# An eight-block transformer on one core: order of work and routing by halves

### What does this kernel compute?

```python
x = x + L0_xattn(ln(x), ctx)   # mLSTM with position embeddings by hop
x = x + L0_ffn(ln(x))          # dense: a shared SwiGLU, and 8 outputs w2[e] of one common hidden layer, top 2 by softmax
x = x + L1_xattn(ln(x), ctx)   # 16 heads of 16, one key/value head made from an argmax over ctx
x = x + L1_ffn(ln(x))          # attention within tokens picked by 8 experts
x = x + L2_xattn(ctx, ln(x))   # softmax attention, 16 heads of 16, biases
x = x + L2_ffn(ln(x))          # 16 experts, top 2, a capacity of 32 tokens per expert and sequence
x = x + L3_xattn(ln(x), ctx)   # softmax attention, 16 heads of 16, biases
x = x + L3_ffn(ln(x))          # 16 SwiGLU experts, top 2, no capacity

# routing of the two blocks with 16 experts
probs = softmax(x @ w_gate); scores, idx = top_k(probs, 2)
```

### Which lines change?

In the dense block, the next sequence's normalization stands ahead of the two hidden products on VectorE. In the attention blocks the prologue takes sequence 2's transposes and queries ahead of the maxima of sequence 0, the statistics of the second half of x stand right after the first transposes instead of behind the split of the maxima, query splits are shared out otherwise between VectorE and GpSimd, and GpSimd fills the value tile's ones behind the second normalization. Routing of the two blocks works on two halves, each with its own bank of logits, counting matmuls included. The last block's results are fetched, added and stored in eight parts, and its wait for the gate weights stands at the first logits. Cut to its core:

```diff
 # phase_ffn0, VectorE, for b in range(B)
                 route(b)
+                if b + 1 < B:
+                    normal(dve, X, work, b + 1, xn, xn_ready)
                 for which in range(2):
                     dve.wait_ge(silu_ready, b * 2 + which + 1)
                     dve.tensor_tensor(hT[:, which, :], gate[:, which, :], PS[:, 3 + 2 * which, :], ALU.mult).then_inc(hidden_ready, 1)
-                if b + 1 < B:
-                    normal(dve, X, work, b + 1, xn, xn_ready)
                 dve.wait_ge(shared_done, b + 1)
 # phase_attention
-                    (1, "kvp"), (1, "ohT"), (1, "mkv")] + [(0, a) for a in MAXIMA[:8]] + [(2, "xT"), (2, "qp")] +
-                   [(0, a) for a in MAXIMA[8:]] + [(0, "nm"), (2, "kvp"), (2, "sc"), (2, "ohT"), (2, "mkv")],
-                2: [(0, "xT"), (0, "qp"), (1, "xT"), (1, "qp")] + [(0, a) for a in MAXIMA[:8]] + [(2, "xT"), (2, "qp")] +
-                   [(0, a) for a in MAXIMA[8:]] + [(0, "nm")]}[min(layer, 2)]
-    Q_BY_VECTOR = 0 if shared_kv else 2
+                    (1, "kvp"), (2, "xT"), (1, "ohT"), (2, "qp"), (1, "mkv")] + [(0, a) for a in MAXIMA[:8]] + [(2, "kvp")] +
+                   [(0, a) for a in MAXIMA[8:]] + [(0, "nm"), (2, "sc"), (2, "ohT"), (2, "mkv")],
+                2: [(0, "xT"), (0, "qp"), (1, "xT"), (1, "qp"), (2, "xT"), (2, "qp")] + [(0, a) for a in MAXIMA] +
+                   [(0, "nm")]}[min(layer, 2)]
+    Q_BY_VECTOR = (1,) if shared_kv else (0, 1)
 # its DMA queue
+            store_q(2)
             stack_max(0)
-            store_q(2)
             stack_q(2)
 # its GpSimd
+            pool.memset(ones[:, :], 1.0).then_inc(ones_ready, 1)
+            pool.wait_ge(ones_ready, 1)
+            pool.wait_ge(xn_ready, 2)
             pool.memset(V[:, :, :, :, HD:VW], 1.0).then_inc(v_ones, 1)
             pool.wait_ge(v_ones, 1)
-            pool.memset(ones[:, :], 1.0).then_inc(ones_ready, 1)
-            pool.wait_ge(ones_ready, 1)
...
 # its VectorE, for b, name in PROLOGUE
                 elif name == "nm":
                     split_max(b)
-                    norm_some(dve, st, X, work, CARRIED * TT, B * TT)
...
                 if name == "xT":
                     wait_filled(dve, b, "xT")
                     normal(dve, X, work, b + 1, xn, xn_ready)
-                if name == "qp" and b < Q_BY_VECTOR:
+                    if b == 0:
+                        norm_some(dve, st, X, work, CARRIED * TT, B * TT)
+                    if b == 2 and shared_kv:
+                        split_q(1)
+                if name == "qp" and not shared_kv and b in Q_BY_VECTOR:
                     split_q(b)
 # routing: route_all becomes route_half, on 8 of the 16 tiles
+def route_half(dve, st, E, half, logits, work, iota, index_of, chosen_of, z_ready, exp_ready, chosen):
+    n = B * TT // 2
+    at = slice(half * n, half * n + n)
+    full = [P, n, E]
+    l, p = lg[:, at, :], ez[:, at, :]
+    st.step(dve.tensor_reduce(mx[:, at], logits, AX.X, ALU.max))
+    st.step(dve.tensor_tensor(l, logits, bc(mx[:, at, None], full), ALU.subtract))
+    dve.tensor_scalar(l, l, -104.0, None, ALU.max).then_inc(z_ready, 1)
+    dve.wait_ge(z_ready, half + 1)
+    for t in range(half * n, half * n + n):
+        last = dve.max(top[:, t, :], lg[:, t, :])
...
+    dve.sem_inc(chosen, 1)
...
 # phase_ffn3 (phase_ffn2 in the same manner, its logits in banks 1 and 6)
-    PARTS = 4
+    PARTS = 8
...
+        lg_ps = [PS[:, 1 - half, 0:HALF * E].rearrange("p (n e) -> p n e", e=E) for half in range(2)]
...
+            def count(half):
+                pe.wait_ge(s["chosen"], half + 1)
+                at = slice(half * HALF, half * HALF + HALF)
                 for ps, with_ in ((before_ps, later_than), (count_ps, all_ones)):
                     for k in range(TOP):
-                        mm = pe.matmul(ps, with_[:, :], oh[:, k, :, :], start=(k == 0), stop=(k == TOP - 1))
+                        mm = pe.matmul(ps[:, at, :], with_[:, :], oh[:, k, at, :], start=(k == 0), stop=(k == TOP - 1))
...
-            dve.wait_ge(s["logits_done"], B)
-            route_all(dve, st, E, lg_ps, rw, iota, s["z_ready"], s["exp_ready"], s["chosen"])
+            for half in range(2):
+                dve.wait_ge(s["logits_done"], (half + 1) * B // 2)
+                route_half(...)
```

More of the change, by code:

```diff
@@ L571, in _ @@
             for b in range(B):
-                if b >= Q_BY_VECTOR:
-                    split_q(b)
                 if shared_kv:
+                    if b not in Q_BY_VECTOR:
+                        split_q(b)
                     stack_shared(b)
-                if layer > 1:
+                else:
+                    if b == 1:
+                        split_q(2)
+                    if b > 2:
+                        split_q(b)
                     values(b)
@@ L796, in take_sums @@
                                ).then_inc(sums_ready[half], 1)
[L798 to L801, removed]
             for b, name in PROLOGUE:
+                if (b, name) == (0, "qp") and layer > 1:
+                    act.wait_ge(bq_loaded, 16)
+                    act.activation(bq[:, :], bq[:, :], ACT.Copy, scale=HD ** -0.5).then_inc(bias_scaled, 1)
+                    act.wait_ge(bias_scaled, 1)
                 if name not in MAXIMA:
@@ L934, in routes_work @@
             sb(f"{tag}_top", [P, n, 8]), sb(f"{tag}_ix", [P, n, 8], U32), sb(f"{tag}_ixf", [P, 2, n]), sb(f"{tag}_oh", [P, 2, n, E]))
-def route_all(dve, st, E, logits, work, iota, z_ready, exp_ready, chosen):
+def route_half(dve, st, E, half, logits, work, iota, index_of, chosen_of, z_ready, exp_ready, chosen):
     lg, mx, ez, rs, top, ix, ixf, oh = work
-    n = B * TT
+    n = B * TT // 2
+    at = slice(half * n, half * n + n)
     full = [P, n, E]
[L942 to L946, removed]
+    l, p = lg[:, at, :], ez[:, at, :]
[4 more added lines that the diff above has]
+    for t in range(half * n, half * n + n):
@@ L947, in route_all @@
         last = dve.max(top[:, t, :], lg[:, t, :])
     st.step(last)
-    for t in range(n):
+    for t in range(half * n, half * n + n):
         last = dve.max_index(ix[:, t, :], top[:, t, :], lg[:, t, :])
     st.step(last)
-    st.step(dve.tensor_copy(ixf[:, :, :], ix[:, :, 0:2].rearrange("p n k -> p k n")))
     for k in range(2):
-        last = dve.tensor_tensor(oh[:, k, :, :], bc(iota[:, None, 0:E], full), bc(ixf[:, k, :, None], full), ALU.is_equal)
+        last = dve.tensor_copy(index_of(k), ix[:, at, k].rearrange("p (t b) -> p t b", t=TT))
@@ L955, in route_all @@
+    st.step(last)
+    of = [P, TT, n // TT, E]
+    for k in range(2):
+        last = dve.tensor_tensor(chosen_of(k), bc(iota[:, None, None, 0:E], of), bc(index_of(k)[:, :, :, None], of), ALU.is_equal)
     st.step(last)
     dve.sem_inc(chosen, 1)
[L957 to L960, removed]
+    dve.wait_ge(exp_ready, half + 1)
@@ L963, in phase_ffn2 @@
+    st.step(dve.tensor_reduce(rs[:, at], p, AX.X, ALU.add))
+    st.step(dve.reciprocal(rs[:, at], rs[:, at]))
+    st.step(dve.tensor_tensor(p, p, bc(rs[:, at, None], full), ALU.mult))
 def phase_ffn2(nc, io, X, C, PS, ident, iota, work, later_than, all_ones, values):
@@ L992, in phase_ffn2 @@
         s = {n: sem(n) for n in names}
-        lg_ps = PS[:, 1, 0:N * E].rearrange("p (n e) -> p n e", e=E)
+        HALF = N // 2
+        BH = B // 2
+        lg_ps = [PS[:, bank, 0:HALF * E].rearrange("p (n e) -> p n e", e=E) for bank in (1, 6)]
         place_ps = PS[:, 0, :].rearrange("p (k n e) -> p k n e", k=TOP, e=E)
@@ L1025, in logits, with places @@
                     for k in range(KD):
-                        mm = pe.matmul(lg_ps[:, t * B + b, :], xT[:, b % 2, k, t * P:(t + 1) * P], wr[:, k, :], start=(k == 0), stop=(k == KD - 1))
+                        mm = pe.matmul(lg_ps[b // BH][:, t * BH + b % BH, :], xT[:, b % 2, k, t * P:(t + 1) * P], wr[:, k, :], start=(k == 0), stop=(k == KD - 1))
                 mm.then_inc(s["logits_done"], 1)
-            def places():
-                pe.wait_ge(s["chosen"], 1)
+            def places(half):
+                pe.wait_ge(s["chosen"], half + 1)
                 runs = [(k, t) for k in range(TOP) for t in range(TT)]
                 for m, (k, t) in enumerate(runs):
-                    at = place_ps[:, k, t * B:(t + 1) * B, :]
-                    mm = pe.matmul(at, later_than[:, :], oh[:, k, t * B:(t + 1) * B, :], start=True, stop=(m == 0))
+                    of = lambda t: slice(t * B + half * BH, t * B + half * BH + BH)
+                    at = place_ps[:, k, of(t), :]
+                    mm = pe.matmul(at, later_than[:, :], oh[:, k, of(t), :], start=True, stop=(m == 0))
                     for n, (k1, t1) in enumerate(runs[:m]):
-                        mm = pe.matmul(at, all_ones[:, :], oh[:, k1, t1 * B:(t1 + 1) * B, :], start=False, stop=(n == m - 1))
+                        mm = pe.matmul(at, all_ones[:, :], oh[:, k1, of(t1), :], start=False, stop=(n == m - 1))
```

(52 more changed lines are left out.)

### What did one profiled run look like?

How to read it: one execution, slowest core, us unless ns; L and a number is a source line. 1 busy time by engine, 2 the same in 40 slices (tenths; PEclk the granted TensorE clock), 3 DMA queues, 4 the chain that set the end, 5 groups by cost and what they waited for, 6 DMA issues and landing times. The chain is left out here.

```text
span 1806.6 us, 27934 instructions
## 1 busy us (share of the span) xinstructions
PE 1476.2 (82%) x10272; PEld 1032.9 (57%) x10272; DVE 1071.4 (59%) x2708; ACT 645.9 (36%) x1232; POOL 521.1 (29%) x565
## 2 busy tenths in 40 slices
PE   5766977776899887889889579987995799859994
PEld 4556766674555555555668446655673466645552
DVE  6676688766554556778326578856424888362223
ACT  4444555521211102445414126651421366403331
POOL 7777677610000032321010032200001331014552
PEclk9887799867899987999789769996996799859997
DMA  6445578602000023331300366310125553462225
GB/s 192 112 123 165 135 203 220 189 12 76 1 1 1 1 50 53 54 46 28 124 0 1 76 111 113 73 45 28 30 87 111 103 103 60 140 205 65 79 79 174
DMA packets 146885, 156.72 MB, mean 87 GB/s; under 512 B 17845, under 2 KB 127041, under 8 KB 143553
## 3 DMA queue, kind: packets, MB, share of 16 engines
q1 hardware_dynamic: 113120, 99.61, 24.1%
q0 software_dynamic: 16896, 46.16, 8.8%
q10 hardware_dynamic: 16736, 9.18, 1.7%
HBM read 125.66 MB, written 28.44 MB: 85 GB/s over the span
## 5 line engine op out<-in xcount | busy, mean ns | idle before, releaser
L1740 POOL DMA_INDIRECT m_rows<-in_L_xattn_rpe,m_idx x258 | 269.7, 1046 | 91.7 <-issue 73.7
L858 DVE TENSOR_REDUCE a_row_max<-banks 128x2 f32<-128x512 f32 x384 | 244.0, 684 | 77.8 <-PE banks L643 72.6
L643 PE MATMUL banks<-a_k_stack,a_q_stack 96*128 96x256 bf16 x768 | 156.0, 295 | 36.2 <-DMA a_q_stack<-a_q_parts_dram 20.2
L789 ACT ACTIVATE a_probs<-banks 128x512 f32<-128x512 f32 x256 | 142.4, 599 | 101.4 <-PE banks L669 99.5
L558 POOL MEMSET a_v<- 128x2048 f32 (+1 forms) x3 | 3.8, 1273 | 526.6 <-POOLq L67 526.6
L643 PEld LDWEIGHTS banks<-a_k_stack,a_q_stack 96*128 96x128 bf16 x768 | 62.4, 102 | 117.2 <-DVE a_row_max L858 32.0
L1860 PE MATMUL banks<-all_ident,m_rows 128*128 128x128 f32 x516 | 82.0, 311 | 51.4 <-DMA m_rows<-in_L_xattn_rpe,m_idx 29.9
L155 PE MATMUL banks<-f_w,f_hT 128*128 128x512 f32 x256 | 112.8, 599 | 0.0
L669 PE MATMUL banks<-a_q_stack,a_k_stack 99*128 99x256 bf16 x512 | 98.3, 279 | 10.3 <-DMA a_q_stack<-a_neg_max_parts 9.8
L687 PE MATMUL banks<-a_probs,a_v 128*32 128x256 f32 x1536 | 104.7, 391 | 2.1 <-ACT a_probs L789 1.4
L1860 PEld LDWEIGHTS banks<-all_ident,m_rows 128*128 128x128 f32 x516 | 68.1, 162 | 62.3 <-DMA m_rows<-in_L_xattn_rpe,m_idx 33.0
(11 more groups left out here) (418 smaller groups left out, 3120.0 us busy)
## 6 DMA issues: line engine op xcount, KB each, us to landing
m_decay<-m_neg_running_max SPq DMA_DIRECT2D x24, 512.0 KB
a_k_stack<-a_k_parts_dram SPq DMA_DIRECT2D x96, 128.0 KB, 6.2
a_q_parts_dram<-a_q_parts SPq DMA_DIRECT2D x24, 384.0 KB, 2.7
a_q_stack<-a_q_parts_dram SPq DMA_DIRECT2D x64, 128.0 KB, 5.1
f_w_w<-in_L_ffn_w SPq DMA_DIRECT2D x32, 256.0 KB, 4.8
a_q_stack<-a_q_parts_dram SPq DMA_DIRECT2D x16, 384.0 KB, 4.8
m_rows<-in_L_xattn_rpe,m_idx POOLq DMA_INDIRECT x258
f_w_qkv<-in_L_ffn_Wqkv SPq DMA_DIRECT2D x8, 512.0 KB, 6.2
```

The lines of the kernel that those rows point to most:

```text
L643: mm = pe.matmul(ps[:, j * S:(j + 1) * S], Q[b % BUFS][0:ROWS, h + j, t * P:(t + 1) * P], K[b % BUFS][0:ROWS, 0 if shared_kv else h + j, : ...
L789: act.activation(probs[:, h % 8, :, :].rearrange("p m s -> p (m s)"), PS[:, n % RING0, :], ACT.Exp).then_inc(exp_done, 1)
L858: dve.tensor_reduce(MX[:, b % 2, t, h:h + 2], bank(b, ("A", i)).rearrange("p (h m) -> p h m", h=2), AX.X, ALU.max).then_inc(emptied(b, ("A ...
L1740: pool.indirect_dma_start(out=rows[:, i % RING, j, :], out_offset=None, in_=io["L0_xattn_rpe"], in_offset=bass.IndirectOffsetOnAxis(ap=idx ...
```

### What were the times without the change?

| what | value |
|---|---|
| median of 3 runs | 1804.72 us (1799.66 to 1805.65) |
| profiled execution, its own time | 1808.35 us |
| span of its trace | 1806.6 us |
| granted TensorE clock, mean of the span | 0.873 |
| TensorE busy | 1476.2 us (82%) |
| VectorE busy | 1071.4 us (59%) |
| ScalarE busy | 645.9 us (36%) |
| GpSimd busy | 521.1 us (29%) |

### What happened to the run time?

Run time went down by 2.6%.

The changed kernel takes 1759.20 us (median of 4 runs, 1753.46 to 1761.31) against 1805.18 us for the kernel before (median of 4 runs, 1799.66 to 1808.23). The ratio is 0.9744, with a 95% interval of 0.9709 to 0.9778: 46 us less. The profiled execution of the changed kernel took 1753.46 us, its span 1751.7 us, against 1806.6 us; so the two traces differ by 54.9 us, more than the medians.

What follows compares the result with a forecast made beforehand. The prediction held that no one engine bounds the span, each phase having its own gaps; 14.4 + 7 + 7 + 4 + 8 + 2, about 42 us less, with some taken off, gave 1766 us, range 1752 to 1783.

Steps and rivals of the forecast that it cites:

- Dense block: Dense block: normalization ahead of the hidden products removes TensorE's 2.06 us idle before the transposes, seven times, 14.4 us.
- Attention: Attention prologues: queries 4.2, first normalization 1.6, statistics 2 minus 1, about 7 us in second and third block, 4 in first.
- Moving sequence 2's queries out of the maxima: Second attention block's prologue: VectorE's 4.16 us idle between the maxima's halves goes, queries moving into TensorE's 9.11 us wait; 4.2 us.
- The first normalization: Second attention block: takes 2.31 us beside GpSimd's value-tile fill, 0.73 us in the dense block; moving the fill gives 1.6 us.
- The statistics delayed the first query split: Attention prologue: statistics, moved earlier, may delay the first query split by about 1 us.
- this old place costs 2 us at the start of the loop: Second attention block: statistics, 2.69 us for their first step alone, leave the loop's start, worth about 2 us there.
- Routing: Routed blocks: first half done under remaining logits, a bit under half of 6.14 plus 3.79 us goes; 4 us each, 8 together.
- The end and the gate: End of the last block: eight parts and the later wait for the gate are worth perhaps 2 us.
- The discount of 3 us: Whole kernel: some taken off the sum of about 42 us for steps given back to other waits.
- The way to the other side: Statistics hold up stacks 6 us per attention block, dense gap becomes a wait, routing overheads double: about 1815 us; slower 0.02.

### Why was the prediction right in direction and size, and where its steps missed?

The forecast was 1766 us, in a range of 1752 to 1783; measured were 1759.2, 46 us less than before. The largest single cause is the dense block: its phase became 20 us shorter, and with that one move made in the kernel before, the launch took 1779.62 us, 24.7 us less. The three attention blocks together gave another 20 us and the two routed blocks with the end 8. These 48 us of the trace stand against a sum of 42, of which 39 were forecast, and the dense block is the main cause of the difference too.

**Dense block, forecast 14.4 us: the mechanism held, the term was mis-sized.** The step was that TensorE's gap of 2.06 us per sequence goes, seven times. The phase became 20.0 us shorter, 232.1 to 212.1 us. Idle time ahead of the transposes fell by 13.7 us, near the forecast (six gaps of 2.06 us went; the seventh was 4.23 us long and only shrank to 2.90 us). The rest came from the clock: behind most gaps TensorE ran at about 0.5 of full speed, 1.2 instead of 2.4 GHz, and the matmuls of the shared output took 2.9 to 3.6 us where 1.9 is possible. Without the gaps they lost 5.8 us in sum, 23.9 to 18.1, and the transposes 0.7. The traced time of the gap was not the price of the gap. How much the clock gives varies: in four traces with the normalization moved the phase took 208.5 to 213.0 us, and behind the one gap left the shared output took 3.62 and 3.18 us in the two longer ones, 1.99 us in the two shorter. With the gap filled by useless matmuls in the kernel before, the shared output took 15.2 us at a clock of 1.00, and the phase was 3.8 us shorter in spite of the extra work. That TensorE's order was at fault, not VectorE's, is shown by the kernel before with only TensorE's shared output put ahead of the transposes: 212.0 us for the phase. The Trainium skill, TensorE: Matmul & The Clock Gate, section What's actually happening, tells of a clock at 1.2 or 2.4 GHz according to how busy the engine has lately been; this trace agrees, with 1.89 us for a shared output at a clock of 1.00 and 3.33 us for the bulk of one at 0.51.

**Attention, forecast 7 us in the second block, 7 in the third and 4 in the first: 5.8, 7.4 and 7.0 measured, but by other terms, so that their sum came out near is in part luck.** Moving sequence 2's queries out of the maxima was forecast at 4.2 us; from the first maximum to their transpose the second block took 10.56 instead of 15.62 us, 5.1 less. The first normalization fell from 2.31 to 0.74 us, as forecast, yet the first maximum came only 0.45 us sooner. The statistics delayed the first query split by 1.0 us, as forecast (it starts at 990.33, its input stood ready at 989.35), but the maxima did not wait for that: with the statistics put back in their old place the first maximum came 20.69 us into the phase, against 20.70. The step that this old place costs 2 us at the start of the loop failed in the second block: with the statistics put back the launch took 1757.73 us against 1759.20, and the block 188.0 us against 188.1. There the first logits began so late that the statistics ended 0.4 us before them; in the kernel before they had ended 2.6 us after the first logits began. In the first block their place did count: in the one trace with them put back the first logits came 2.6 to 4.0 us later than in three without.

A wait was not foreseen: in the second block the maxima come sooner, while the DMA queue is still full of sequence 2's keys, and the first logits wait 7.85 instead of 4.83 us. With those keys issued behind the maxima the wait was 5.25 us, but the block only 0.3 us shorter. So it is not shown that the block pays for the 3.0 us by which its wait grew. The loop behind the wait is 3.3 us shorter in the changed kernel. Of these, 2.8 us lie ahead of the fifth pair of logit matmuls (7.64 instead of 10.40 us), at a granted clock of 0.78 where it was 0.50; with the statistics put back that stretch also took 7.64 us at 0.78, so they are not the reason, and no run isolates what is. In the first block, the changed code took 228.3, 230.4 and 231.4 us in three traces, against 235.3 before, so 4 to 7 us. In the third it took 189.6 and 190.3 us in two traces, against 193.5 to 197.0 us for the old code in four, so 3 to 7 us.

**Routing, forecast 4 us in each block: 4.0 in the last one, about 2.2 in the other.** The step was that with the first half done under the remaining logits, a bit under half of routing and counting goes. In the last block it did, 10.06 to 6.05 us. In the other, from the last logits to the first dispatch, 15.6 us became 13.4 us: its counting is made of many narrow matmuls, and halving their columns from 128 to 64 did not make them faster, so the two halves cost 4.3 and 4.5 us where the whole had cost 4.6. In the last block the same halving, from 256 to 128 columns, brought the 3.79 us of the whole to about 2.1 us for each half.

**The end and the gate, forecast 2 us: about 1.4.** From the first fetch of results to the end it was 20.3 instead of 21.2 us; the logits ended 0.5 us sooner after the start of the phase.

**The discount of 3 us** for steps given back to other waits was not needed in sum: the dense block alone gave 5.6 us more than its term, which is more than the 2 us by which routing and the end fell short. The way to the other side, statistics that hold up the stacks by 6 us in each block, did not occur: the delay was 1.0 us at the query split and none at the first maximum. The 1815 us named for it are not added up from rows.

### What carries over to other kernels?

When a gap on TensorE is priced, look at the durations of the same matmuls behind gaps and away from them: here the slow matmuls behind it added 42% to what the idle time itself cost (5.8 on 13.7 us). An in-order engine that waits for one operand while the next job's operands are ready can be cured from either side, by producing the operand sooner or by swapping the two jobs. Before a stage is pulled forward, check what its small transfers will queue behind; and when a wait becomes shorter, check that the end of the phase moves with it: here a wait shorter by 2.6 us moved the end of its block by 0.3 us. Before a matmul is halved by columns, check that its time depends on them.

### What did the runs show of the hardware that was not expected?

Gaps of the same 2.06 us were not all followed by the same clock: behind six of them in the kernel before the shared output took 1.89 us twice and 2.92 to 3.54 us four times. The 64-column fp32 matmuls of the routed block took as long as those with 128 columns, about 0.21 us per row of the trace, at a granted clock of 0.5 in that stretch; the weight loads beside them, equal in number, filled nearly all of that time, which would explain it, though no run tests it.
